# Preparations of a four-layer graph network: transposes issued one tile ahead, statistics and weights moved into layer 1, spreading copies of layer 2 dealt out by head

## The edit

Preparations: TensorE issues the transpose of tile t+1 ahead of the product of tile t. In preparation 1, VectorE makes the copies into `rows` and `cols` that ScalarE made; in preparation 2, VectorE makes `hcol` from PSUM, and ScalarE copies `cols` from `hcol`. Layer 1's VectorE loop takes the statistics of the previous tile, and the rest of the statistics ends layer 1. The weights of layer 2 have room of their own, are loaded ahead of layer 1 and worked out ahead of its loop. Layer 0 sends the first rank keys after the stores of tile 24 instead of 16, and TensorE sums the ranks after 14 pairs of tiles instead of 12. In layer 2 ScalarE copies all spread products of head 2 and VectorE those of head 3; heads 0 and 1 are shared as before, with the sums, the leaky step and the masking between the copies. `P2` starts with `P2b` instead of `cols`.

```diff
-RANKS_AFTER = 12
+RANKS_AFTER = 14
+RANKS_SENT = 24
...
-                if t == T // 2:
+                if t == RANKS_SENT:
                     ranks_sync(y, 0)
...
 def prep_vector(v, n, stats=True):
+            def kept_rows(t, p):
+                v.wait_ge(q["hrow_ready"], t + 1)
+                v.tensor_copy(rows[:, t, :], hrow[p][:, :]).then_inc(q["kept"], 1)
+                v.wait_ge(q["hT_ready"], t + 1)
+                v.tensor_copy(cols[:, bass.ts(t, P)], pT[p][:, :]).then_inc(q["hcol_ready"], 1)
+
+            def turned_and_weighed(t, p):
+                v.wait_ge(q["hT_ready"], t + 1)
+                if not below(t, 2):
+                    v.wait_ge(q["w_ready"], t - 1)
+                    v.wait_ge(q["kept"], t - 1)
+                v.tensor_copy(hcol[p][:, :], pT[p][:, :]).then_inc(q["hcol_ready"], 1)
+                if not below(t, 1):
+                    weights(t - 1, 1 - p)
...
 def prep_scalar(a, n):
+                if not below(t, 2) and n == 1:
+                    a.wait_ge(q["kept"], t - 1)
                 a.activation(rows[:, t, :] if n == 3 else hrow[p][:, :], xs[:, t, :], ACT.Relu,
                              bias=nmr[:, bass.ds(t, 1)], scale=rstd[:, bass.ds(t, 1)]).then_inc(q["hrow_ready"], 1)
-                if n == 1:
-                    a.wait_ge(q["hrow_ready"], t + 1)
-                    a.copy(rows[:, t, :], hrow[p][:, :])
...
                 else:
-                    a.copy(cols[:, bass.ts(t, P)], pT[p][:, :]).then_inc(q["hcol_ready"], 1)
+                    a.wait_ge(q["hcol_ready"], t + 1)
+                    a.copy(cols[:, bass.ts(t, P)], hcol[p][:, :]).then_inc(q["kept"], 1)
...
-                    if n < 3:
+                    if n in (0, 2):
                         turned(t, p)
...
 def prep_tensor(e, n, between=None):
+            def two(u, last=False):
+
                 for p in range(2):
                     t = 2 * u + p
+                    if not (last and p == 1):
+                        turned(t + 1, 1 - p)
                     if n in (0, 2):
+                        weighed(t, p)
+            turned(0, 0)
             two(0)
...
 def l1_sync(y):
+            y.dma_start(w2s[:, 0:D], W2).then_inc(L2["w_in"], 16)
+            y.dma_start(asd[:, :, :, :].rearrange("p h a f -> p (h a f)"),
+                        a2.rearrange("h f -> (h f)").unsqueeze(0).to_broadcast([P, 2 * D])).then_inc(L2["w_in"], 16)
...
 def l1_vector(v):
+            def stats(t):
+
+                v.wait_ge(L1["o_read"], t + 1)
+                v.bn_stats(bst[:, t, :], xs[:, t, :]).then_inc(stat_own, 1)
...
+                if not below(t, 1):
+                    stats(t - 1)
                 finish(u, p)
...
-            pairs(v, tile)
-            v.wait_ge(L1["o_read"], T)
+            peeled_pairs(v, tile)
+            stats(T - 1)
+            row_scales_vector(v, STATS[2])
             v.sem_inc(layer_done[1], 1)
...
-        P2 = [cols, P2b]
+        P2 = [P2b, cols]
...
+        def by_scalar(k):
+
+            return k % 2 == 1 if k < 2 * GROUPS else k < 3 * GROUPS
...
 def l2_vector(v):
+            def spread(h):
+                for k in range(GROUPS * h, GROUPS * (h + 1)):
+                    if by_scalar(k):
+                        continue
                     v.wait_ge(L2["d_ready"], k + 1)
-                    v.tensor_copy(dbc[:, k // GROUPS, (k % GROUPS) * 512:(k % GROUPS + 1) * 512], pX[k % 4][:, :])\
+                    v.tensor_copy(dbc[:, h, (k % GROUPS) * 512:(k % GROUPS + 1) * 512], pX[k % 4][:, :])\
                      .then_inc(L2["d_outV"], 1)
...
+            spread(0)
             mask(0)
-            for h in range(2):
-                leaky(0, h)
-                masked(0, h)
+            spread(1)
+            leaky(0, 0)
+            masked(0, 0)
+            spread(3)
+            leaky(0, 1)
+            masked(0, 1)
             peeled_pairs(v, tile)
...
 def l2_scalar(a):
+            a.wait_ge(prep_sems[2]["w_out"], T)
+            for h in range(2):
+                spread(h)
+                a.wait_ge(L2["d_outV"], GROUPS // 2 * (h + 1))
+                a.wait_ge(L2["d_outA"], GROUPS // 2 * (h + 1))
+                sums(0, h)
+            spread(2)
+            exps(0, 0, 0)
             a.wait_ge(L2["d_outV"], HEADS * GROUPS // 2)
             a.wait_ge(L2["d_outA"], HEADS * GROUPS // 2)
-            a.wait_ge(prep_sems[2]["w_out"], T)
-            sums(0, 0)
-            sums(0, 1)
-            exps(0, 0, 0)
             a.wait_ge(L2["p_ready"], 1)
             sums(0, 2)
             peeled_pairs(a, tile)
...
 def l2_tensor(e):
-                    e.wait_ge(L2["d_outA" if k % 2 else "d_outV"], (k - 4) // 2 + 1)
+                    e.wait_ge(L2["d_outA" if by_scalar(k - 4) else "d_outV"], copied_upto(k - 4))
...
+            e.wait_ge(L2["d_outV"], HEADS * GROUPS // 2)
+            e.wait_ge(L2["d_outA"], HEADS * GROUPS // 2)
             tail_start(e, L2, P2[0])
             peeled_pairs(e, tile)
...
 block.vector
             prep_vector(v, 1)
+            l2_weights_vector(v)
...
-            l2_weights_vector(v)
-            prep_vector(v, 2)
+            prep_vector(v, 2, stats=False)
             l2_vector(v)
```

More of the change, by code:

```diff
@@ L150, in build @@
         brow = sb("brow", [P, D])
+        w2s = sb("w2s", [P, D + HEADS])
+        asd = sb("asd", [P, HEADS, 2, HD])
+        wa = sb("wa", [P, D])
+        wd = sb("wd", [P, HEADS])
+        wrep = sb("wrep", [P, HEADS, P])
         x_loaded, w_loaded, consts = sem("x_loaded"), sem("w_loaded"), sem("consts")
@@ L160, in build @@
         prep_sems = [layer_sems(f"{n}prep", "hrow_ready" + " hT_ready hcol_ready" * (n < 3)
-                                + " w_ready w_out" * (n in (0, 2)) + " arow" * (n == 0)) for n in range(4)]
+                                + " kept" * (n in (1, 2)) + " w_ready w_out" * (n in (0, 2)) + " arow" * (n == 0)) for n in range(4)]
         layer_done = [sem(f"layer_done{n}") for n in range(3)]
@@ L254, in build @@
         dbc = sb("dbc", [P, HEADS, N], F32, z2)
[L255 to L259, removed]
         si = sb("si", [P, T, HEADS], F32, z2)
@@ L305, in row_stats_vector, with row_scales_vector @@
                     v.bn_stats(bst[:, 4 * u + k, :], src[:, 4 * u + k, :]).then_inc(stat_own, 1)
+            row_scales_vector(v, turn_no)
+        def row_scales_vector(v, turn_no):
+            own = (2 * T + 1) * turn_no
             v.wait_ge(stat_own, own + T)
@@ L319, in root_scalar, with prep_vector, weights @@
             a.activation(std[:, :], std[:, :], ACT.Sqrt).then_inc(stat_var, 1)
-        def prep_vector(v, n):
+        def prep_vector(v, n, stats=True):
             q = prep_sems[n]
-            def weights(u, p):
-                t = 2 * u + p
+            def weights(t, p):
                 v.wait_ge(q["w_ready"], t + 1)
-                v.tensor_copy(rows[:, t, :], pW[p][:, 0:D])
-                v.tensor_copy(si[:, t, :], pW[p][:, D:D + HEADS]).then_inc(q["w_out"], 1)
-            row_stats_vector(v, xs, STATS[n])
+                if n == 2:
+                    v.tensor_copy(rows[:, t, :], pW[p][:, 0:D])
+                    v.tensor_copy(si[:, t, :], pW[p][:, D:D + HEADS]).then_inc(q["w_out"], 1)
+            def kept_rows(t, p):
[11 more added lines that the diff above has]
+                    weights(t - 1, 1 - p)
+            if stats:
+                row_stats_vector(v, xs, STATS[n])
+            if n == 1:
+                with v.Fori(0, T // 2) as u:
+                    kept_rows(2 * u, 0)
+                    kept_rows(2 * u + 1, 1)
             if n == 2:
-                weights(0, 0)
-                weights(0, 1)
+                turned_and_weighed(0, 0)
+                turned_and_weighed(1, 1)
                 with v.Fori(1, T // 2) as u:
-                    weights(u, 0)
-                    weights(u, 1)
+                    turned_and_weighed(2 * u, 0)
+                    turned_and_weighed(2 * u + 1, 1)
+                weights(T - 1, 1)
         def prep_scalar(a, n):
@@ L360, in turned @@
             def turned(t, p):
-                a.wait_ge(q["hT_ready"], t + 1)
-                if n in (0, 2):
+                if n == 0:
+                    a.wait_ge(q["hT_ready"], t + 1)
                     if not below(t, 2):
@@ L365, in turned @@
                     a.copy(hcol[p][:, :], pT[p][:, :]).then_inc(q["hcol_ready"], 1)
-                    if n == 2:
-                        a.copy(cols[:, bass.ts(t, P)], pT[p][:, :])
-                else:
-                    a.copy(cols[:, bass.ts(t, P)], pT[p][:, :]).then_inc(q["hcol_ready"], 1)
+                else:
+                    a.wait_ge(q["hcol_ready"], t + 1)
+                    a.copy(cols[:, bass.ts(t, P)], hcol[p][:, :]).then_inc(q["kept"], 1)
             def two(u, last=False):
@@ L395, in prep_tensor, with turned, weighed @@
             q = prep_sems[n]
-            def two(u):
+            def turned(t, p):
```

(48 more changed lines are left out.)

## The computation

```python
h = relu(layernorm(x))
# layer 0: GATv2, 4 heads of 32
pair = leaky((h@W_l)[:, None] + (h@W_r)[None])       # slope 0.2, per head
alpha = softmax(where(adj, einsum('ijhd,d->ijh', pair, a), -1e9), axis=1)
x = x + relu(layernorm(einsum('ijh,jhd->ihd', alpha, h@W_v)) * g + b)
# layer 1: scores e_k = (h*W[k]) @ h.T + b[k]; adj picks k (here only adj == 1 occurs)
x = x + softmax(where(adj == 1, leaky(e_0), -9e15)) @ h
# layer 2: GAT, 4 heads of 32
Wx = (h @ W).reshape(n, 4, 32)
e = leaky(e_src[:, None, :] + e_dst[None, :, :])       # e_src, e_dst: (n, 4)
x = x + einsum('ijh,jhf->ihf', softmax(where(adj == 0, -inf, e), axis=1), Wx)
# layer 3
x = x + (h + adj.astype(f32) @ h)
```

## The kernel as it stood

| what | value |
|---|---|
| time, median of 3 runs | 5508.32 us (5507.03 to 5509.13) |
| profiled execution, its own time | 5507.86 us |
| its span in the profile | 5506.1 us |
| PE, PEld, DVE, ACT, POOL busy | 87%, 74%, 53%, 45%, 23% |
| chain that ended last, by engine | PE 66%, POOL 11%, DVE 10%, issue 6%, DMA 3%, ACT 2% |
| layer 0, layer 1, layer 2, layer 3, roughly | to 1902, to 2596, to 5230, to the end |

### Profiler output for the unedited kernel

How to read it: one execution, slowest core, us unless ns; L and a number is a source line. 1 busy time by engine, 2 the same in 40 slices (tenths; PEclk the granted TensorE clock), 3 DMA queues, 4 the chain that set the end, 5 groups by cost and what they waited for, 6 DMA issues and landing times.

```text
span 5506.1 us, 64893 instructions
## 1 busy us (share of the span) xinstructions
PE 4772.0 (87%) x24354; PEld 4079.3 (74%) x24354; DVE 2926.8 (53%) x4758; ACT 2474.3 (45%) x2836; POOL 1250.6 (23%) x1341
## 2 busy tenths in 40 slices
PE   3677777777777479997799999999999999999979
PEld 1455555555555246666599999999999999999956
DVE  6357446456465446665554555455545554555354
ACT  2243042032011167775555555555555555555455
POOL 0777677677777200000000000000000000000000
PEclk6778787787788689999555555555555555555589
DMA  6565565465544312221000000000000000000076
GB/s 237 143 210 176 136 221 185 124 222 178 128 145 133 99 73 107 107 107 62 31 16 31 30 30 15 30 30 30 17 29 30 30 18 27 30 30 15 1 260 244
DMA packets 103419, 519.08 MB, mean 94 GB/s; under 512 B 26960, under 2 KB 40272, under 8 KB 82800
## 3 DMA queue, kind: packets, MB, share of 16 engines
q0 software_dynamic: 65088, 233.39, 14.6%
q1 hardware_dynamic: 38192, 283.87, 14.2%
HBM read 506.40 MB, written 10.77 MB: 94 GB/s over the span
## 4 chain that ended last, share of the span: by engine, by line
PE 66%; POOL 11%; DVE 10%; issue 6%; DMA 3%; ACT 2%; SPq 0%; DVEq 0%; ACTq 0%; POOLq 0%
PE pO L1454 29%; PE pX L1010 19%; POOL ring L754 10%; PE pS L1185 4%; PE pO L1046 4%; PE pO L1569 3%; DVE cand L442 2%; DVE ring L496 2%; PE pE L690 1%; DMA ring<-kv_rows,idx 1%; PE pK L682 1%; DVE key L435 1%; PE pK L685 1%; DVE top L458 1%; PE pXb L1558 1%
## 5 line engine op out<-in xcount | busy, mean ns | idle before, releaser
L1454 PEld LDWEIGHTS pO<-rows,pT_ring 128*128 128x128 f32 x8192 | 1873.8, 334 | 0.9 <-ACT pT_ring L1042 0.9
L1454 PE MATMUL pO<-rows,pT_ring 128*128 128x32 f32 x8192 | 1796.8, 384 | 0.5 <-ACT pT_ring L1042 0.5
L1042 ACT COPY pT_ring<-pX 128x512 f32<-128x512 f32 x1280 | 736.8, 584 | 1207.1 <-PE pX L1010 1188.5
L754 POOL DMA_INDIRECT ring<-kv_rows,idx x1216 | 1153.2, 948 | 384.0 <-issue 365.2
L1331 DVE SCALAR_TENSOR_TENSOR Z<-Z 128x4096 f32<-128x4096 f32 x128 | 566.5, 4425 | 1090.8 <-ACT Z L1400 1089.7
L643 ACT ACTIVATE kl<-pK 128x1024 f32<-128x1024 f32 (+3 forms) x168 | 157.2, 939 | 1151.2 <-PE pK L685 1151.2
L682 PE MATMUL pK<-ident,lrow 128*128 128x512 f32 (+1 forms) x624 | 401.6, 731 | 274.4 <-DMA ring<-kv_rows,idx 274.3
L1341 DVE CUSTOM_DVE_ANT_0 Z<-Z,mask 128x4096 f32<-128x4096 f32 x128 | 566.5, 4426 | 26.0 <-DVE Z L1331 26.0
L1010 PE MATMUL pX<-ident,cols 128*128 128x128 f32 x2048 | 559.8, 429 | 17.6 <-ACT cols L1411 17.6
L1010 PE MATMUL pX<-ident,P2b 128*128 128x128 f32 x2048 | 560.5, 429 | 0.0
L685 PEld LDWEIGHTS pK<-ident,ring 128*128 128x128 f32 x2432 | 382.9, 224 | 188.9 <-issue 187.9
(11 more groups left out here) (173 smaller groups left out, 4781.6 us busy)
## 6 DMA issues: line engine op xcount, KB each, us to landing
adj<-in_adj_dram SPq DMA_DIRECT2D x96, 2048.0 KB, 8.1
pre_adj<-in_adj_dram SPq DMA_DIRECT2D x25, 2048.0 KB, 8.9
ring<-kv_rows,idx POOLq DMA_INDIRECT x1216, 2.8
first_adj<-in_adj_dram SPq DMA_DIRECT2D x4, 2048.0 KB, 16.9
adj_tile<-in_adj_dram SPq DMA_DIRECT2D x3, 2048.0 KB, 17.1
kv_rows<-kvs SPq DMA_DIRECT2D x64, 65.0 KB, 2.1
l_rows<-kvs SPq DMA_DIRECT2D x32, 64.0 KB, 1.9
rkeys<-rank_keys SPq DMA_DIRECT2D x4, 512.0 KB, 4.3
```

The source lines that it names most:

```text
L754: g.indirect_dma_start(out=out, out_offset=None, in_=rows_of, in_offset=bass.IndirectOffsetOnAxis(ap=index, axis=0))\
L1042: a.copy(pT_ring[:, at:at + 512], pX[g % 4][:, :]).then_inc(L["evac"], 1)
L1454: lambda j, pT: e.matmul(pO[p][:, f], pT, rows[:, j, f], start=(j == 0), stop=(j == T - 1)), h == HEADS - 1)
```

## Forecast, written ahead of the run

The prediction took four serial stretches as what the change acts on, with TensorE's own work setting the pace inside layers 1 and 2. Terms 12 - 13 - 15 - 11 - 13 = -40 gave 5468 us, range 5440 to 5492.

## Measured

The edit saved 0.78% of the run time.

The changed kernel takes 5465.40 us (median of 4 runs, 5465.14 to 5465.69), the kernel before 5508.47 us beside it: a ratio of 0.9922, 95% interval 0.9905 to 0.9939. That is 43.1 us or 0.8% faster. The profiled execution took 5465.69 us, with a span of 5463.9 us.

What follows compares the result with a forecast made beforehand.

Steps and rivals of the forecast that it cites:

- Rank keys of layer 0 sent behind the stores of 24 tiles: Start of layer 0: keys wait for 17 tiles of SyncE's stores, ending near 95.5 us; +12 us.
- bad case: Layer 0: the later start meets more loads and a lower clock for 60 us more, 5528 us; slower given 0.07.
- Preparation 1 with its copies on VectorE: Preparation 1, ahead of layer 1: 0.65 us a tile instead of 1.06 with both copies on VectorE; -13 us.
- Masks behind preparation 1: Between preparation 1 and layer 1: masks move behind the preparation, still ahead of the first scores; 0 us.
- Joint of layers 1 and 2: Last residual of layer 1 to first activation of preparation 2: of 20 us some 5 stay; -15 us.
- Preparation 2 with the transposes a tile ahead: Preparation 2, ahead of layer 2: 1.42 us a tile falls to TensorE's own 1.05; -11 us.
- Spreading dealt by head: Start of layer 2: 34 us instead of 48 to first transposed P; -14 us, 1 back when head 1 is late.
- The clock: Layer 2: a clock staying at 1.00 instead of 0.50 takes hundreds of us away; a few per cent, outside the range.
- layer 1's loop: Inside layer 1: TensorE's own work sets the pace, and no change was expected.

## Review

### Why the prediction was right, and where its terms were off

The main cause of the 43 us is that four pieces of serial work between the layers became shorter, 54 us in all, while TensorE's work inside layers 1 and 2 stayed the same, and that a later start of layer 0 took 12 us of it back. By the two traces: joint of layers 1 and 2 -16.2 us, spreading and first P of layer 2 -14.4, preparation 2 -13.0, preparation 1 -10.1, start of layer 0 +12.4; the rest sums to -0.9. That makes -42.2 us of span. The forecast was 5468 us, the time 5465.4.

- Rank keys of layer 0 sent behind the stores of 24 tiles: forecast +12 us, by 17 tiles at 1.78 us of SyncE's issuing each. The keys left at 95.67 us (forecast 95.5, where 17 times 1.78 from 64.9 is 95.2), and the first gather came 12.4 us later. With only this put back the kernel took 5450.39 us, 15.0 us less. So this part of the change is a plain loss. It is more than 12.4 us because, with this put back, the keys left 1.3 us earlier than in the kernel before, and the time from the first gather to preparation 1 was 1.1 us shorter. The delay went unreduced through 1777 us of layer 0. The forecast's bad case, that it would grow there by 60 us through loads and clock, came to 0.3 us.
- Preparation 1 with its copies on VectorE: forecast -13 us, measured -10.1. This term was mis-sized. I took 0.65 us a tile; it was about 0.74 (23.9 us for 32 tiles). ScalarE's activation takes 0.49 us but comes only every 0.74: with two `hrow` buffers it must wait until the tile two before has been transposed and copied by VectorE. These waits are the idle time that the trace shows, 3.3 us for the transposes and 3.2 for the copies. Part of the miss came with TensorE's new order: with only that put back, this stretch took 23.5 us instead of 25.0 (first activation to the first scaled columns `hs` of layer 1), by a cause that isn't shown. The copies were not put back by themselves, so that they made the 10.1 us is read from the two traces. Freeing an engine of two copies didn't bring it down to its own instruction here, where two buffers tie it to the next engine.
- Masks behind preparation 1: forecast 0. From the first `hs` to layer 1's first transpose of P (a tile of weights) it took 27.6 us in both kernels.
- Joint of layers 1 and 2: forecast -15 us, measured -16.2, from 20.2 to 4.1. With only the statistics put back behind the loop the kernel took 5474.74 us, 9.3 us more; the other 7 us are put down to the load and working out of layer 2's weights (VectorE had waited 5.40 us for that load), which was not undone by itself. The statistics cost nothing inside the loop, 616.9 us with them and without.
- Preparation 2 with the transposes a tile ahead: forecast -11 us, measured -13.0 (46.6 to 33.6). The mechanism was right, and this term was too small: 32 tiles at the forecast's own 1.42 less 1.05 us are 11.8, not 11, the stretch had been 46.6 us and not 32 times 1.42, and products start 1.02 us apart. With only the order put back, preparation 2 took 50.4 us and the kernel 5483.86, 18.5 us more. So the order made all of it, and the moved copies without it lost 3.8 us against the kernel before.
- Spreading dealt by head: forecast -14 us with 1 us lost later, measured -14.4 with nothing lost. With only this put back the kernel took 5480.15 us, 14.8 us more. That 1 us would come back because the second head is late was wrong: in the changed kernel TensorE was busy for 19.96 of the 20 us from 2680 to 2700, where the second head's P was due.
- The clock. The forecast saw that layer 2 stood at a granted clock of 0.50 with TensorE fully busy, that its entry might bring it to 1.00, and that this would take hundreds of us away; it gave that a few per cent and left it out of the range. In the changed kernel it didn't happen, though the pause ahead of layer 2 shrank from 17.6 to 0.8 us: TensorE entered at 1.00, waited 2.25 us for the first copies, and fell to 0.50. So a short pause ahead of layer 2 was not enough. That the high level can last there was shown beside it. With 20 filling products and the second head's P ready, so that this wait was gone, the kernel took 4369.20 us. With 14 us of idle time in place of the products it took 5478.98 us.

The terms' errors (+3 us for preparation 1, -2 for preparation 2, and about -1 each for the joint, the spreading and layer 1's loop) add up to some 8 us and partly cancel, so the sum was off by 2 us only. That closeness is luck; that every term came within 3 us is not.

### What to carry to other kernels

Walk the joints between stages one by one and price each by its own chain; these held 54 us of gain and 12 us of loss in a kernel where the loops of layers 1 and 2 kept their times within 1 us. Undo each part alone before keeping a bundle: here one part cost 15 us under the cover of the others. And where the clock row shows the low level through a long, fully busy stage, look at how TensorE enters it: in this kernel that was worth 25 times the whole change.

### What the hardware showed that I had not expected

The same stream of transposes and 32-column products ran for practically its whole length at either level of TensorE's clock, whichever it had 6 us after its start. At 0.50 (1.2 GHz) layer 2 took 2513.5 us from first transpose to last residual (2669.13 to 5182.64) with TensorE 100% busy in every window from 3000 to 5000, and the clock never rose. At 1.00 (2.4 GHz) it took 1399.7 us (2686.05 to 4085.76), with TensorE busy 97% of the time and held up at times by ScalarE's copies (29 us in all), and the clock never fell. One group of the stream, in the timeline at 0.50 and in the timeline at 1.00:

```profile
2676.55 1.09 PE L1046 MATMUL pX<-ident,P2b 128*128 128x128 f32 x4
2677.43 1.75 PE L1519 MATMUL pO<-rows,pT_ring 128*128 128x32 f32 x8
```

```profile
3001.66 0.63 PE L1046 MATMUL pX<-ident,cols 128*128 128x128 f32 x4
3002.13 0.98 PE L1522 MATMUL pO<-rows,pT_ring 128*128 128x32 f32 x8
```

All four executions of the kernel with the filling products took 4368.43 to 4369.79 us, at a mean granted clock of 0.883 to 0.887. Of the kernel before, which idles 17.6 us ahead of layer 2, one execution took 4394.74 us at a mean clock of 0.882. It was 1112 to 1117 us shorter than the six others beside it, and 1113.8 us is what layer 2 differs by between the two levels. By an estimate from these numbers, that execution had layer 2 at the high level from about its start, and then the program alone doesn't settle the level. Its trace was not kept, so how it came there isn't shown.

Other work behaved otherwise. Preparation 2 of the changed kernel (transposes and 132-column products) was 98% busy at 0.51, and the 512-column spread products behind it raised the clock to 1.00. Layer 1, which makes the same transposes with products of 128 columns, ran at 0.98 to 1.00 in the windows from 1981 to 2560, with TensorE about 95% busy.

The Trainium skill, "TensorE: Matmul & The Clock Gate", in its Part 1 ("What's actually happening"), says that the throttled state is the default and that activity releases it. The fall to 0.50 in the idle stretch of 14 us agrees with it, and so does the rise under the spread products. The 2500 us at 0.50 with TensorE fully busy do not, and neither do the 33 us of preparation 2 at 0.51: there being busy released nothing, and the measurement decides. The same page's Part 4 ("PE-mode transpose") says that full rate doesn't engage for transposes; in the changed kernel layer 2's own work didn't bring the clock back either, but in the run with the filling products its transposes ran at 1.00, four in 0.63 us instead of 1.09.

Open: whether in the changed kernel it is the 2.25 us wait, or something else in the first microseconds of layer 2, that lets the clock fall. Removing the wait without the products, but behind 14 us of idle time, brought nothing; the products with the wait left in, and the wait removed with neither products nor idle time, were not tried. Nor is it known how often the kernel before or the changed one reaches the high level by itself: of the kernel before one execution did, and of the changed kernel none of four.
